# Loading the node weights during the graph product before them, and finishing the first layer norm's last tile inside the graph product behind it

**Trace summary.** How to read it: one execution, slowest core, us unless ns; L and a number is a source line. 1 busy time by engine, 2 the same in 40 slices (tenths; PEclk the granted TensorE clock), 3 DMA queues, 4 the chain that set the end, 5 groups by cost and what they waited for, 6 DMA issues and landing times. The chain is left out here.

```text
span 2589.8 us, 46889 instructions
## 1 busy us (share of the span) xinstructions
PE 2380.8 (92%) x14471; PEld 1511.9 (58%) x14471; DVE 2210.5 (85%) x3335; ACT 1855.2 (72%) x3479; POOL 691.4 (27%) x674
## 2 busy tenths in 40 slices
PE   4989976999999999999999999999999997999399
PEld 3779965555555555555555555555555553555277
DVE  5337747999999999999999999999999996999622
ACT  4436643887887888888888788778888875888453
POOL 1027832222122222222221222312222232454300
PEclk9989987999999999999999999999999998999799
DMA  4022100010110111110110110011101101000001
GB/s 117 0 41 50 42 9 25 17 21 21 20 22 19 22 21 21 22 21 17 22 22 21 22 22 21 17 22 21 21 22 22 21 18 45 1 0 0 0 1 33
DMA packets 93741, 58.38 MB, mean 23 GB/s; under 512 B 73448, under 2 KB 74992, under 8 KB 93424
## 3 DMA queue, kind: packets, MB, share of 16 engines
q1 hardware_dynamic: 93552, 56.06, 10.1%
HBM read 44.24 MB, written 4.46 MB: 19 GB/s over the span
## 5 line engine op out<-in xcount | busy, mean ns | idle before, releaser
L1119 PEld LDWEIGHTS turnedh<-ident,scoreh 128*128 128x128 f32 x4096 | 455.3, 141 | 322.7 <-issue 204.3
L1162 ACT ACTIVATE scoreh<-scoreh,lowh 128x1024 f32<-128x1024 f32 x514 | 595.7, 1159 | 64.3 <-DVE lowh L1149 64.3
L1149 DVE CUSTOM_DVE_ANT_0 scoreh<-scoreh,zeroh 128x1024 f32<-128x1024 f32 x515 | 635.5, 1234 | 0.0
L1139 DVE TENSOR_TENSOR scoreh<-s_psh,adjs 128x1024 f32<-128x1024 f32 x516 | 624.6, 1211 | 11.3 <-PE s_psh L1109 11.3
L1172 ACT ACTIVATE prob_th<-turnedh 128x512 f32<-128x512 f32 x1024 | 555.7, 599 | 66.5 <-PE turnedh L1119 66.2
L1119 PE MATMUL turnedh<-ident,scoreh 128*128 128x128 f32 x4096 | 548.6, 277 | 7.2 <-issue 3.8
L1129 PE MATMUL o_psh<-prob_th,valuesh 128*64 128x512 f32 x2064 | 499.6, 605 | 2.1 <-DVE o_norm L1490 2.1
L1424 POOL TENSOR_TENSOR cat<-cat,positive 128x512 f32<-128x512 f32 x130 | 186.1, 1431 | 835.4 <-ACT positive L1366 835.4
L1144 DVE TENSOR_SCALAR zeroh<-scoreh 128x1024 f32<-128x1024 f32 x516 | 400.1, 775 | 0.0
L1109 PE MATMUL s_psh<-v_hh,xx_hh 64*128 64x512 f32 x1032 | 234.8, 451 | 4.3 <-DVE scoreh L1139 1.8
L1129 PEld LDWEIGHTS o_psh<-prob_th,valuesh 128*64 128x64 f32 x2064 | 125.5, 136 | 193.4 <-issue 192.1
(11 more groups left out here) (227 smaller groups left out, 3929.5 us busy)
## 6 DMA issues: line engine op xcount, KB each, us to landing
rinv_rows<-rinv_line SPq DMA_DIRECT2D x128, 256.0 KB, 4.0
node_a<-y SPq DMA_DIRECT2D x21, 256.0 KB, 3.5
adjs<-in_adj SPq DMA_DIRECT2D x8, 512.0 KB, 7.0
res<-in_x SPq DMA_DIRECT2D x8, 256.0 KB, 5.0
res_kept<-res SPq DMA_DIRECT2D x8, 256.0 KB, 2.0
rinv_line<-rinvh SPq DMA_DIRECT2D x128, 2.0 KB, 1.4
res_again<-res_kept SPq DMA_DIRECT2D x1, 2048.0 KB, 8.0
out<-res_again SPq DMA_DIRECT2D x8, 256.0 KB, 2.6
```

Source lines behind the costliest of these rows:

```text
L1119: ins = nc.tensor.transpose(self.turned[k][:, m * P:(m + 1) * P], self.score[:, j % 4, c:c + P], ident[:])
L1139: nc.vector.tensor_tensor(self.score[:, j % 4, :], self.s_ps[j % 2][:], adjs[:, j, :], ALU.mult)\
L1149: nc.vector.tensor_tensor_reduce(self.score[:, j % 4, :], self.score[:, j % 4, :], self.zero[:, j % 2, :], 1.0, 3.0e38, ALU.add, ALU.min, ...
L1162: nc.scalar.activation(self.score[:, j % 4, :], self.score[:, j % 4, :], ACT.Exp, scale=-1.0, bias=self.low[:, slot, j:j + 1], accum_out=s ...
```

**Old kernel.**

| what | value |
|---|---|
| median of 3 runs | 2590.71 us (2590.36 to 2590.79) |
| profiled execution, its own time | 2591.62 us |
| its span in the trace | 2589.8 us |
| mean granted TensorE clock | 0.974 of full speed |
| TensorE busy | 2380.8 us (92%) |
| VectorE busy | 2210.5 us (85%) |
| ScalarE busy | 1855.2 us (72%) |
| GpSimd busy | 691.4 us (27%) |
| granted clock 151 to 172 us, and 342 to 362 us | 0.70, and 0.57 |
| last tile's layer norm, first reduction to end of the last split | 345.57 to 354.20 us |

**Reference program.**

```python
def _L0_gnn_ref(x, A, embedding, weight, bias):
    w = einsum('nd,dkio->nkio', embedding, weight)
    b = einsum('nd,do->no', embedding, bias)
    As = [eye(N), A, 2.0 * (A @ A) - eye(N)]
    x_g = einsum('knm,bmc->bnkc', stack(As), x)
    return einsum('bnki,nkio->bno', x_g, w) + b

def _L1_gnn_ref(X, A, W):
    A_td = A + eye(n)
    dinv = rsqrt(sum(A_td, axis=1))
    A_hat = dinv[:, None] * A_td * dinv[None, :]
    H = einsum('bmd,nm->bnd', X, A_hat)
    return einsum('bnd,kd->bnk', H, W)

h = maximum(_layernorm(x), 0.0);  x = x + _L0_gnn_ref(h, adj, ...)
h = maximum(_layernorm(x), 0.0);  x = x + _L1_gnn_ref(h, adj, W)
...
```

**Change tried.** The DMAs of the weights, of the bias rows and of the first tile's x and y1 go into a sync block of product "1", into tiles (`NodeTiles`) that are allocated before it; the sum y1 and its parts of product "0" go to the tiles `high` and `low`. The first tile's ScalarE copies into `node_a` fall away for x and y1. ScalarE instead of VectorE copies the turned embedding; GpSimd instead of VectorE writes the zero half of `w_low`. The last tile's centring, variance, scaling and split (and the split of the tile before it) move from the end of `node_weights` into the beginning of product "2", interleaved with its staging; there the second half of the first output tile's sum waits for them.

```diff
-        def graph_product(tag, v_high, v_low, finish, degrees=False, unrolled=False):
+        def graph_product(tag, v_high, v_low, finish, degrees=False, unrolled=False, before=None):
...
                     def multiply(t, u, half):
                         pe.wait_ge(low_ok, 2 * t + half + 1)
+                        if before and first(t) and half:
+                            pe.wait_ge(before.low_ok, T)
...
                     for u in range(2):
                         stage(u, u)
+                    if before:
+                        before.norm.squares(a, T - 1)
+                        before.scale_rows(a, T - 2)
                     split_high(0, 0)
+                    if before:
+                        before.norm.root(a, T - 1)
+                        before.scale_rows(a, T - 1)
                     steps(a, step)
...
+                    if before:
+                        before.norm.centre(v, T - 1)
+                        before.norm.variance(v, T - 1)
                     split_low(0, 0)
+                    if before:
+                        before.norm.scale(v, T - 1)
                     steps(v, step)
...
+                if before:
+                    @block.gpsimd
+                    def _(pool):
+                        for t in (T - 2, T - 1):
+                            before.split_rows(pool, t)
...
+        class RowsNorm:
...
+            def scale_rows(self, a, t):
+                a.wait_ge(self.norm.act_ok, self.norm.past + t + 1)
+                nc.scalar.activation(self.y[:, t], act[:, t], ACT.Copy, scale=dinv[:, t:t + 1])\
+                    .then_inc(self.scaled_ok, 1)
+                a.wait_ge(self.scaled_ok, t + 1)
+                nc.scalar.activation(self.high[:, t], self.y[:, t], ACT.Copy).then_inc(self.high_ok, 1)
+
+            def split_rows(self, pool, t):
+                pool.wait_ge(self.high_ok, t + 1)
+                nc.gpsimd.tensor_tensor(self.low[:, t], self.y[:, t], self.high[:, t].bitcast(F32), ALU.subtract)\
+                    .then_inc(self.low_ok, 1)
...
+        class ChebyshevLoad(Chebyshev):
...
+            def load(self, sp):
+                w = self.weights
+                rows = l0_w.rearrange("d k i o -> (k i) d o")
+                sp.dma_start(w.rows[:, 0], rows[0:P]).then_inc(w.rows_in, 16)
+                for k in range(2):
+                    sp.dma_start(w.rows[k * C:(k + 1) * C, 1], rows[P:P + C]).then_inc(w.rows_in, 16)
+                sp.dma_start(w.bias[:], l0_b).then_inc(w.bias_in, 16)
+                sp.dma_start(w.node[:, :, 0, :], act[:, 0]).then_inc(w.moved, 16)
+                sp.dma_start(w.node[:, :, 1, :], self.first[:, 0]).then_inc(w.moved, 16)
...
-                    nc.scalar.activation(node_a[:, :, 0, :], act[:, 0], ACT.Copy)
-                    nc.scalar.activation(node_a[:, :, 1, :], y1[:, 0], ACT.Copy).then_inc(staged, 1)
+                    for half in range(2):
+                        a.wait_ge(emb_ps, half + 1)
+                        nc.scalar.activation(emb_turned[half][0:D], prod[0][0:D, half], ACT.Copy).then_inc(emb_steps, 1)
...
-                    stage_emb(0)
                     for which in range(2):
                         split_high(0, which)
+                    stage_emb(0)
...
-                    norm.squares(a, T - 1)
-                    scale_rows(T - 2)
-                    norm.root(a, T - 1)
-                    scale_rows(T - 1)
...
+                    pe.wait_ge(moved, 32)
+                    turn(turned_a)
                     pe.wait_ge(staged, 1)
-                    turn(turned_a)
-                    pe.wait_ge(staged, 2)
                     turn(turned_b)
...
+                    pool.wait_ge(w_in, 48)
                     pool.wait_ge(scaled_ok, 2)
+                    pool.wait_ge(pair_ok, 2)
+                    nc.gpsimd.tensor_tensor(w_low[C:P, 1], w_rows[C:P, 1], w_rows[C:P, 1], ALU.subtract)\
+                        .then_inc(w_low_ok, 1)
...
                         if t >= 2:
-                            split_rows(t - 2)
-                    split_rows(T - 2)
-                    split_rows(T - 1)
+                            rows1.split_rows(pool, t - 2)
...
-                    for half in range(2):
-                        v.wait_ge(emb_ps, half + 1)
-                        nc.vector.tensor_copy(emb_turned[0:D, half * 512:(half + 1) * 512], prod[0][0:D, half])\
-                            .then_inc(emb_steps, 1)
...
-                    nc.vector.tensor_tensor(w_low[C:P, 1], w_rows[C:P, 1], w_rows[C:P, 1], ALU.subtract)\
-                        .then_inc(w_low_ok, 1)
-                    v.wait_ge(w_low_ok, 3)
...
-                    v.wait_ge(pair_ok, 4 * T + 2)
-                    norm.centre(v, T - 1)
-                    norm.variance(v, T - 1)
-                    norm.scale(v, T - 1)
-                    v.wait_ge(norm.act_ok, norm.past + T)
...
-                node_weights(y1, y2, high, low)
-
-            graph_product("2", high, low, MixNorm(bd1[:], y1), unrolled=True)
+                weights = NodeTiles(layer0)
+                graph_product("1", high, low, ChebyshevLoad(y2, act, weights, y1))
+                node_weights(y1, y2, weights, rows1)
+
+            graph_product("2", high, low, MixNorm(bd1[:], y1), unrolled=True, before=rows1)
```

More of the change, by code:

```diff
@@ L323, in _ @@
                                                 m_pair[ks, :, 0, ks].bitcast(F32), ALU.subtract).then_inc(dve_done, 1)
-        w_in, bias_in = sems(whole, "nw_in", "nw_bias_in")
         res_kept = nc.dram_tensor("res_kept", (P, T * B * C), F32, kind="Internal").ap()
@@ L681, in root, with __init__ @@
                                      bias=tiny[:, 0:1]).then_inc(self.rooted, 1)
+        class RowsNorm:
+            def __init__(self, ctx, y, high, low):
+                self.y, self.high, self.low = y, high, low
+                self.square = sb("square1", [P, HN], ctx=ctx)
+                self.norm = TileNorm(ctx, "1", 4, self.square[:].rearrange("p (s b c) -> p s b c", s=1, b=B))
+                self.scaled_ok, self.high_ok, self.low_ok = sems(ctx, "rows_scaled", "rows_high", "rows_low")
+            def scale_rows(self, a, t):
[8 more added lines that the diff above has]
+                    .then_inc(self.low_ok, 1)
+        class NodeTiles:
+            def __init__(self, ctx):
+                self.rows = sb("w_rows", [P, 2, D, O], ctx=ctx)
+                self.bias = sb("bias_rows", [D, O], ctx=ctx)
+                self.node = sb("node", [P, B, 2, C], ctx=ctx)
+                self.rows_in, self.bias_in, self.moved = sems(ctx, "nw_in", "nw_bias_in", "nw_moved")
+        class ChebyshevLoad(Chebyshev):
+            def __init__(self, y, x, weights, first):
+                Chebyshev.__init__(self, y, x)
+                self.weights, self.first, self.sync = weights, first, self.load
+            def load(self, sp):
[7 more added lines that the diff above has]
+                sp.dma_start(w.node[:, :, 1, :], self.first[:, 0]).then_inc(w.moved, 16)
         class MixNorm(Mix):
@@ L732, in spill, with node_weights @@
                 sp.wait_ge(kept, 16 * T)
-        def node_weights(y1, y2, high, low):
+        def node_weights(y1, y2, weights, rows1):
             with ExitStack() as ctx:
-                w_rows = sb("w_rows", [P, 2, D, O], ctx=ctx)
-                bias_rows = sb("bias_rows", [D, O], ctx=ctx)
+                w_rows, bias_rows, node_a, norm = weights.rows, weights.bias, weights.node, rows1.norm
+                w_in, bias_in, moved = weights.rows_in, weights.bias_in, weights.moved
                 w_high = sb("w_high", [P, 2, D, O], F32R, ctx=ctx)
                 w_low = sb("w_low", [P, 2, D, O], F32R, ctx=ctx)
-                emb_turned = sb("emb_turned", [P, N], ctx=ctx)
-                node_a = sb("node_a", [P, B, 2, C], ctx=ctx)
+                bias_t = sb("bias_t", [P, HN], ctx=ctx)
+                emb_turned = (bias_t, rows1.square)
                 feat_h = sb("feat_h", [P, 2, B, P], F32R, ctx=ctx)
@@ L754, in node_weights @@
                     .rearrange("p (a h d k o) -> p a h d k o", a=2, h=2, d=D // 4, k=2)
-                bias = emb_turned[:, 0:HN].rearrange("p (t o) -> p t o", t=T)
-                norm = TileNorm(ctx, "1", 4, emb_turned[:, HN:].rearrange("p (s b c) -> p s b c", s=1, b=B))
+                bias = bias_t[:].rearrange("p (t o) -> p t o", t=T)
                 turned_a = ps("turned_a", [P, B * P], ctx)
@@ L761, in node_weights @@
                                for k in range(2))
[L762 to L765, removed]
+                (w_high_ok, w_low_ok, staged, moved_b, emb_ok, turned_ok, high_ok, low_ok, prod_ok, prod_used, steps,
+                 emb_ps, emb_steps, bias_ps, bias_ok, scaled_ok, tree_steps, pair_ok, std_ok, dinv_ok) = sems(
+                    ctx, "nw_w_high", "nw_w_low", "nw_staged", "nw_moved_b", "nw_emb", "nw_turned", "nw_high", "nw_low",
```

(25 more changed lines are left out.)

**Predicted.** TensorE was taken to bound the node weights once products run, and later steps too. Start 9.7 us plus half of 1.8 us of low clock made 10.6; with 4.5 at the end, 15.1 us off: 2575.6 us, range 2571.5 to 2581.0.

**Effect.** Change in run time: -0.51%.

| | before | changed kernel |
|---|---|---|
| median of 5 runs each | 2590.74 us (2590.36 to 2592.78) | 2579.59 us (2576.36 to 2580.27) |
| profiled execution, its own time | 2591.62 us | 2580.27 us |
| its span | 2589.8 us | 2578.5 us |

The ratio is 0.9949, with a 95% interval of 0.9936 to 0.9961. That is 11.15 us off by the medians; the forecast was 15.1 us off and 2575.6 us, with 2571.5 to 2581.0 as its range.

What follows compares the result with a forecast made beforehand.

Steps and rivals of the forecast that it cites:

- the two mechanisms: Node weights: an earlier first product, together 10.6 us with the clock saving, and an earlier third graph product, 4.5 us.
- the start: Second graph product to node weights: first product near 159.2 us instead of 168.89, 9.7 us gained.
- the moved norm: Node weights into third graph product: the last GpSimd split's half ends near 358.1 instead of 362.61, 4.5 us gained.
- the low clock: First 19 node-weights products, 0.21 us each against 0.12 later: half of those 1.8 us counted as saved.
- nothing downstream would give time back: Behind the two changed places: the 15.1 us sum is kept, since TensorE bounds the later steps too.
- The strongest case against: First two node-weights tiles: interrupted TensorE stays at low clock, 320 matmuls cost 29 us, time 2604; slower given 0.02.

**Why the prediction was right, and which terms were mis-sized.**

The direction and the two mechanisms were right. The main cause of the gain is that two waits at the edges of the node-weights stage went away. The weights' DMA, for which VectorE had waited 8.55 us, was taken out of the start: the stretch from the end of the second graph product to the first product of the node weights fell from 17.72 us (17.11 in a second trace) to 8.96. And the last tile's layer norm was overlapped with the start of the third graph product: the stretch from the last product to the second half of that stage's first sum fell from 23.16 us to 17.55. Each holds alone: with the new start only, the kernel took 2584.47 us against 2591.77, with the moved norm only 2585.56, which is 7.3 and 6.2 us off. The two add to 13.5, where the whole change measured 12.6 beside the same runs, and 11.15 in the first comparison.

The prediction's total of 15.1 us was too high. By the first pair of traces, the start gave 0.9 us less than forecast, the low clock took 1.7 us more, the moved norm gave 0.8 us more net of what was given back, and what lies ahead of the two places and behind them took 2.0 us more on balance. That is 3.8 us less than 15.1, and the terms partly cancelled. Step by step:

- It put the first product at 159.2 us, reached by way of the bias matmuls on TensorE. It came at 159.29, but the changed trace had reached that stage 0.84 us earlier, so this term was 8.8 us and not 9.7. The step that failed was what ends last: it followed the bias, which was done at 157.46 (the transposes ahead of it had started at 153.81 and not near 155), while VectorE was ready only at 159.0. That the two marks agree to 0.1 us is luck. VectorE took 4.04 us for two subtractions that had taken 2.34, since GpSimd had been given the third one (the zero half) to do beside it. With the zero half back on VectorE, they took 2.33 us and the start 8.63: moving 1.22 us of work off VectorE had cost it 1.7 us. The Trainium skill, "SBUF — State Buffer", section "Who interferes with whom", says that a VectorE instruction with two SBUF inputs and a GpSimd instruction that reads SBUF exclude each other for the whole instruction. The trace agrees: one VectorE subtraction kept its 1.20 us, and the other took 2.91 and ended 1.08 us after the GpSimd subtraction of 2.20 us that ran beside it.

- It counted 0.9 us saved on the low clock of the first products. This term had the wrong sign in every trace of the whole change. The bias matmuls did run at the high clock (2.15 us for 3.64), but the granted clock fell behind them: 0.56 over the first 6.7 us of products. Measured against the one trace without a low clock there (of the kernel with the wait filled, told below), the changed kernel lost 2.59 and 2.53 us on its first 30 products, the kernel before 1.77 and 2.06, and the kernel with the new start alone, which has the same start, 1.68. What makes the clock fall stays open. With 16 unused transposes put into the gap, which cut TensorE's wait from 2.46 to 0.62 us, the granted clock stayed at 1.00 and those 2.59 us were gone. But that is one execution. In the kernel with the new start alone the clock fell at 157.0 us, while TensorE ran its bias matmuls and before this gap began. And at the beginning of the second graph product, where no run altered TensorE's work and where it waits 3.3 us in every trace, the clock fell in six of eight traces, and not in the one with the transposes. So the gap was not the whole cause, and how much of the 2.59 us the transposes would bring in other executions isn't shown. The Trainium skill, "TensorE: Matmul & The Clock Gate", section "Why this matters for your kernels", advises against idle gaps of TensorE mid-kernel, but only against gaps a little longer than this one. The traces differ: the clock fell with no wait longer than 2.46 us in this stage, and with the new start alone behind waits of 1.05 and 1.24 us, and the measurement decides.

- It gave the moved norm 4.5 us; it brought 5.6, of which 0.3 were given back before the attention heads. The third graph product opened as forecast, 7.8 us behind the last product where it had opened 15.1 us behind it, but VectorE's steps of the norm were cheaper at the new place: 0.17 and 0.69 us for two scalings that took 0.61 and 1.42 at the old one, with a GpSimd split beside each of them. That the split is what slowed them was not tried by itself.

- It held that nothing downstream would give time back. In the first pair of traces, the attention heads and all behind took 2.83 us more in the changed kernel. That isn't the change's doing: two traces of the unaltered old kernel took 2159.3 and 2162.0 us there, and a variant with the whole change took 2159.1. In the two traces of the old kernel TensorE's busy time moves along with it (2028.04 and 2032.90 us for the same 12149 matmuls), and between the two attention stages the granted clock was 0.80 in one and 0.73 in the other. The stretch ahead, where the change only adds loads, took 148.42 to 151.17 us in eight traces, both ends in kernels without these loads. So the prediction should have carried some 3 us of spread of the kernel's own at either place. What decides the clock of one execution there stays open.

The strongest case against, a low clock for the first two tiles and 29 us, did not come: the low clock lasted for 27 products.

**What to carry to other kernels.**

When a wait that ended last is taken out of a stage's start-up, sum the start-up of each engine again before you name the next limit: here it was the engine that had waited, and work shifted from it to GpSimd slowed it by more than the work was worth. A shorter start doesn't bring the matrix engine's clock back by itself: here the low clock ran on into the products. Throw-away transposes in the wait ahead of them came with 2.6 us less on the first products in the one execution that tried them; such a gain has to be seen in several executions before it is built on, because the clock fell or stayed up at an unaltered place as well. A boundary between two stages is worth overlapping when only a part of the next stage needs what comes last.

**What the runs showed of the hardware.**

In the changed kernel the granted clock fell to its low level 1.5 us into a wait of TensorE of 2.46 us, though TensorE had run transposes and bias matmuls at the high level for 4.9 of the 6.2 us before the wait; in the one execution with the wait filled down to 0.62 us it didn't fall. It can also fall while TensorE is at work: with the new start alone it fell in the second half of the bias matmuls. And the same work behind the same wait of 3.3 us, at the beginning of the second graph product, came with a low clock in six traces (its first 16 transposes took 3.48 us in the changed kernel) and not in two (2.04 us in both). GpSimd's memsets, which read nothing, seem to be slowed beside VectorE's casts too: two of the four took 0.86 us instead of 0.31, and the two casts 1.61 instead of 1.29. This was seen in every trace of the new start and wasn't tried by itself.
